# An attention and mixture-of-experts block: the opening's tiles dealt anew, kept outputs added one by one, stores in another order

**Profiler page.** One profiled execution on the slowest core, in us unless ns is written; L12 is line 12 of the kernel. 1 busy time (PEld: TensorE's weight loads), 2 busy tenths in 40 slices (PEclk: granted clock), 3 DMA queues, 4 the chain that ended last, 5 costly groups with the idle time before them and its releaser, 6 DMA issues.

```text
span 332.0 us, 10425 instructions
## 1 busy us (share of the span) xinstructions
PE 288.4 (87%) x3860; PEld 248.9 (75%) x3860; DVE 260.1 (78%) x518; ACT 215.6 (65%) x654; POOL 205.6 (62%) x209
## 2 busy tenths in 40 slices
PE   0789657999999999987999999999999999988740
PEld 0689335666666666666999999999999999976630
DVE  4968899999999999998686786666666666489840
ACT  3843245767777777667677677777777777786420
POOL 1630106787877878770377676776776877634991
PEclk9999969999999999999999999999999999999985
DMA  7999997111111111115123222222222221119922
GB/s 217 260 165 185 158 340 191 45 51 42 51 48 43 47 51 42 44 50 130 26 57 76 72 67 73 66 61 70 77 68 58 74 65 35 33 48 276 291 83 79
DMA packets 44337, 32.48 MB, mean 98 GB/s; under 512 B 3786, under 2 KB 40557, under 8 KB 44288
## 3 DMA queue, kind: packets, MB, share of 16 engines
q1 hardware_dynamic: 39968, 23.36, 31.1%
q0 software_dynamic: 4320, 8.47, 7.8%
HBM read 16.47 MB, written 15.80 MB: 97 GB/s over the span
## 4 chain that ended last, share of the span: by engine, by line
PE 44%; DVE 24%; issue 13%; POOL 7%; DMA 6%; ACT 2%; SPq 1%; POOLq 1%; DVEq 0%
PE t_ps L642 19%; PE y_ps L651 19%; DVE sb_mx L1015 9%; DVE sb_rsum L1036 6%; PE v_ps L634 2%; POOL sb_expert_weights L427 2%; DMA sb_expert_weights<-token_results 2%; POOL sb_acc L434 2%; PE y_ps L479 2%; DMA sb_acc<-in_L_attn_x 2%; DVE sb_probs L1028 1%; DVE sb_rope_products L809 1%; PE t_ps L471 1%; ACT sb_xn L685 1%; DMA slot_rows<-sb_xn,sb_pos 1%
## 5 line engine op out<-in xcount | busy, mean ns | idle before, releaser
L414 POOL DMA_INDIRECT token_results<-sb_ys,sb_xs x71 | 84.7, 1193 | 50.5 <-ACT sb_ys L768 30.3
L761 ACT ACTIVATE sb_hT<-t_ps,sb_wl 128x128 f32<-128x128 f32 x284 | 81.0, 368 | 35.9 <-PE t_ps L642 35.9
L390 POOL DMA_INDIRECT slot_rows<-sb_xn,sb_pos x64 | 61.9, 967 | 28.4 <-issue 17.1
L642 PE MATMUL t_ps<-sb_xsT,sb_wl 128*128 128x128 f32 x568 | 75.1, 276 | 0.0
L1050 DVE COPY sb_wl<-sb_expert_weights 128x1156 f32 x71 | 56.5, 796 | 23.6 <-issue 23.6
L651 PE MATMUL y_ps<-sb_wl,sb_hT 128*128 128x128 f32 x560 | 74.1, 276 | 0.0
L642 PEld LDWEIGHTS t_ps<-sb_xsT,sb_wl 128*128 128x128 f32 x568 | 69.1, 192 | 0.1
L651 PEld LDWEIGHTS y_ps<-sb_wl,sb_hT 128*128 128x128 f32 x560 | 68.2, 192 | 0.2
L740 ACT ACTIVATE sb_probsT<-t_ps 128x1024 f32<-128x1024 f32 x32 | 32.8, 1026 | 19.9 <-PE t_ps L576 19.7
L1028 DVE TENSOR_TENSOR sb_probs<-s_ps,sb_mx 128x1024 f32<-128x1024 f32 x32 | 39.2, 1224 | 1.1
L1015 DVE TENSOR_REDUCE sb_mx<-s_ps 128x16 f32<-128x1024 f32 x32 | 38.9, 1214 | 0.0
(11 more groups left out here) (125 smaller groups left out, 387.0 us busy)
## 6 DMA issues: line engine op xcount, KB each, us to landing
slot_rows<-sb_zeros SPq DMA_DIRECT2D x1, 4680.0 KB, 31.9
sb_xs<-slot_rows SPq DMA_DIRECT2D x36, 130.0 KB, 2.3
sb_expert_weights<-in_L_ffn_w SPq DMA_DIRECT2D x1, 2048.0 KB
sb_expert_weights<-in_L_ffn_w SPq DMA_DIRECT2D x8, 256.0 KB
sb_acc<-in_L_attn_x SPq DMA_DIRECT2D x3, 384.0 KB, 5.7
token_results<-sb_ys,sb_xs POOLq DMA_INDIRECT x71
slot_rows<-sb_xn,sb_pos POOLq DMA_INDIRECT x64, 2.4
sb_acc<-in_L_attn_x SPq DMA_DIRECT2D x2, 320.0 KB, 5.4
```

The source lines that it names most:

```text
L390: pool.indirect_dma_start(xg_dram, bass.IndirectOffsetOnAxis(ap=pos[:, k, t:t + 1], axis=0), xn[:, t, :], None).then_inc(scattered[h], 16)
L414: pool.indirect_dma_start(y_dram, bass.IndirectOffsetOnAxis(ap=xs[:, u, ICOL:ROW].bitcast(I32), axis=0), ys[:, w, :], None, bounds_check=T ...
L642: mm = pe.matmul(t_ps[:, FC * (m % 2) + f, :], wl[:, m % RING, f * P:(f + 1) * P], xsT[:, m % 2, :], start=True, stop=True)
L761: ins = act.activation(hT[:, m % 2, f, :], t_ps[:, FC * (m % 2) + f, :], ACT.Gelu, bias=wl[:, m % RING, W_B1 + f:W_B1 + f + 1])
```

**Timings so far.**

| what | before |
|---|---|
| median of 3 runs | 332.67 us (331.88 to 334.83) |
| the profiled execution | 333.85 us, its span 332.0 us |
| TensorE busy | 288.4 us (87%) |
| VectorE busy | 260.1 us (78%) |
| ScalarE busy | 215.6 us (65%) |
| GpSimd busy | 205.6 us (62%) |
| the chain that ended last, by engine | PE 44%, DVE 24%, issue 13%, POOL 7%, DMA 6% |

**Task.**

```python
x = L0_attn_x                                   # (2, 2048, 128), float32
xn = layernorm(x)                               # over the last axis
attn: qkv = xn @ w_attn.T; 16 heads of 8, chunks of 64 tokens, RoPE on q and k
      p = softmax(q @ k.T / sqrt(8)) within a chunk; y = (p @ v) @ w_proj.T
ffn:  logits = xn @ gate_w + gate_b             # 8 experts
      top 2 of 8, softmax over the two; each expert: gelu(xn @ w1 + b1) @ w2 + b2, hidden 512
out = x + attn(xn) + ffn(xn)
```

**Change tried.** Eight tiles (24 to 31) instead of four are normalised by VectorE, each as soon as its group's statistics are there. TensorE's opening is written out: each group of transposes is issued ahead of the logits of the group before, as before, but the last group of transposes comes ahead of the first projection, and the last two groups of logits after it; a logits matmul has 8 columns instead of 128. VectorE copies the last group of transposes before it multiplies the first projection. GpSimd adds every kept output of tiles 0 to 27 singly: 0 to 22 during the experts, 23 and 24 ahead of the final sums, 25, 26 and 27 between them. The stores go in the order 0, 1, 4, 2, 5, 3, 6.

```diff
--- before.py
+++ after.py
@@ -209,7 +209,6 @@
             sem("qk_done"), sem("sines_done"), sem("prod_done"), sem("sw_done"), sem("rot_done"), sem("km_ready"))
         v_done, vbd_ready, s_done, max_done, sub_done = (
             sem("v_done"), sem("vbd_ready"), sem("s_done"), sem("max_done"), sem("sub_done"))
-        added_early = sem("added_early")
         rsum_done, o_kept, kept_added = sem("rsum_done"), sem("o_kept"), sem("kept_added")
         t_done, pT_ready, y_done, yT_ready, o_done, acc_done = (
             sem("t_done"), sem("pT_ready"), sem("y_done"), sem("yT_ready"), sem("o_done"), sem("acc_done"))
@@ -228,7 +227,7 @@
         lg_ps = y_ps[:, :, :].rearrange("p a c -> p (a c)")
 
         PARTS = (0, 4, 9, 14, 20, 26, TILES)
-        BY_DVE = TILES - 4
+        BY_DVE = TILES - 8
 
 
         def everything(attention, experts, between):
@@ -325,7 +324,7 @@
                 ts = slice(GROUPS[g], GROUPS[g + 1])
                 for k in range(TOP_K):
                     sp.dma_start(got[k][:, ts, :], y_t[k][:, ts, :]).then_inc(got_in[g], 16)
-            for g in range(len(GROUPS) - 1):
+            for g in STORE_ORDER:
                 ts = slice(GROUPS[g], GROUPS[g + 1])
                 if g < FIRST_ADDED:
                     sp.wait_ge(tile_done, ADD_ORDER.index(g) + 1)
@@ -408,30 +407,36 @@
                     turn(pair)
 
 
+            def add_kept(t):
+
+                pool.wait_ge(o_kept, t + 1)
+                pool.tensor_tensor(acc[:, t:t + 1, :], acc[:, t:t + 1, :], kept(slice(t, t + 1)), ALU.add).then_inc(kept_added, 1)
+
             for m in range(SLOT_TILES):
                 u, w = m % XS_RING, m % RING
                 pool.wait_ge(scaled, m + 1)
                 pool.indirect_dma_start(y_dram, bass.IndirectOffsetOnAxis(ap=xs[:, u, ICOL:ROW].bitcast(I32), axis=0),
                                         ys[:, w, :], None, bounds_check=TOP_K * TOKENS - 1,
                                         oob_is_err=False).then_inc(res_out[w], 16)
-                if m % 3 == 2 and m // 3 < ADDED_EARLY:
-                    t = m // 3
-                    pool.wait_ge(o_kept, t + 1)
-                    pool.tensor_tensor(acc[:, t:t + 1, :], acc[:, t:t + 1, :], kept(slice(t, t + 1)), ALU.add).then_inc(added_early, 1)
-
-
-            pool.wait_ge(added_early, ADDED_EARLY)
+                if m % 3 == 2:
+                    add_kept(m // 3)
+
+            add_kept(23)
+            add_kept(24)
             for a, g in enumerate(ADD_ORDER):
                 ts = slice(GROUPS[g], GROUPS[g + 1])
                 pool.wait_ge(got_in[g], 32)
                 pool.tensor_tensor(got[1][:, ts, :], got[0][:, ts, :], got[1][:, ts, :], ALU.add).then_inc(part_done, 1)
                 pool.wait_ge(part_done, a + 1)
-                if g == FIRST_ADDED - 1:
-
-                    pool.wait_ge(o_kept, GROUPS[g + 1])
-                    pool.tensor_tensor(got[1][:, ts, :], got[1][:, ts, :], kept(ts), ALU.add).then_inc(kept_added, 1)
-                    pool.wait_ge(kept_added, 1)
+                if g < FIRST_ADDED:
+
+                    pool.wait_ge(kept_added, GROUPS[g + 1])
                 pool.tensor_tensor(acc[:, ts, :], acc[:, ts, :], got[1][:, ts, :], ALU.add).then_inc(tile_done, 1)
+                if a == 0:
+                    add_kept(25)
+                if a == 1:
+                    add_kept(26)
+                    add_kept(27)
 
 
         @block.tensor
@@ -459,36 +464,50 @@
                 mm.then_inc(sqk_done, 1)
 
             pe.wait_ge(consts_in, 16)
-            for g in range(TILES // 4 + 1):
-                if g < TILES // 4:
-                    if 4 * g < BY_DVE:
-                        pe.wait_ge(xn_ready, 4 * g + 4)
-                    else:
-                        pe.wait_ge(last_xn_ready, 4 * g + 4 - BY_DVE)
-
-                    wait_from(pe, xnT_ready, g - 1)
-                    for u in range(4):
-                        mm = pe.transpose(t_ps[:, 4 * (g % 2) + u, :], xn[:, 4 * g + u, 0:C], ident)
-                    mm.then_inc(xnT_done, 1)
-                if g == 1:
-                    pe.wait_ge(gate_in, 32)
-                if g >= 1:
-                    pe.wait_ge(xnT_ready, g)
-                    for u in range(4):
-                        t = 4 * (g - 1) + u
-                        mm = pe.matmul(lg_ps[:, t * E:t * E + P], xnT[:, t * P:(t + 1) * P], wgate[:, :],
-                                       start=True, stop=True)
-                    mm.then_inc(lg_done, 1)
-                if g == 3:
-
-                    pe.wait_ge(wraw_in, 48)
-                    for s in range(4):
-                        pe.transpose(s_ps[:, s, 0:P], raw[:, s, :], ident)
-                    pe.transpose(s_ps[:, 0, 2 * P:2 * P + E * FC], raw[0:E * FC, 4, :], kc[0:E * FC, K_ID:K_ID + E * FC]).then_inc(wT_done, 1)
-                if g == 6:
-
-                    pe.wait_ge(wT_copied, WT_COPIES)
-                    project(0)
+            def transposes(g):
+
+                if 4 * g < BY_DVE:
+                    pe.wait_ge(xn_ready, 4 * g + 4)
+                else:
+                    pe.wait_ge(last_xn_ready, 4 * g + 4 - BY_DVE)
+
+                wait_from(pe, xnT_ready, g - 1)
+                for u in range(4):
+                    mm = pe.transpose(t_ps[:, 4 * (g % 2) + u, :], xn[:, 4 * g + u, 0:C], ident)
+                mm.then_inc(xnT_done, 1)
+
+            def logits(g):
+
+                pe.wait_ge(xnT_ready, g + 1)
+                for t in range(4 * g, 4 * g + 4):
+                    mm = pe.matmul(lg_ps[:, t * E:(t + 1) * E], xnT[:, t * P:(t + 1) * P], wgate[:, 0:E],
+                                   start=True, stop=True)
+                mm.then_inc(lg_done, 1)
+
+            transposes(0)
+            transposes(1)
+            pe.wait_ge(gate_in, 32)
+            logits(0)
+            transposes(2)
+            logits(1)
+            transposes(3)
+            logits(2)
+
+            pe.wait_ge(wraw_in, 48)
+            for s in range(4):
+                pe.transpose(s_ps[:, s, 0:P], raw[:, s, :], ident)
+            pe.transpose(s_ps[:, 0, 2 * P:2 * P + E * FC], raw[0:E * FC, 4, :], kc[0:E * FC, K_ID:K_ID + E * FC]).then_inc(wT_done, 1)
+            transposes(4)
+            logits(3)
+            transposes(5)
+            logits(4)
+            transposes(6)
+            logits(5)
+            transposes(7)
+            pe.wait_ge(wT_copied, WT_COPIES)
+            project(0)
+            logits(6)
+            logits(7)
 
             def early_values(batches):
 
@@ -826,16 +845,17 @@
                 keep_transposes(i)
                 row_stats(3 + i)
             keep_transposes(3)
-            keep_transposes(4)
-            dve.wait_ge(mshift_ready, len(PARTS) - 1)
             for t in range(BY_DVE, TILES):
+                if t == PARTS[-2]:
+                    keep_transposes(4)
+                dve.wait_ge(mshift_ready, sum(t >= p for p in PARTS))
                 dve.tensor_scalar(xn[:, t, 0:C], acc[:, t, :], rstd[:, t:t + 1], mshift[:, t:t + 1],
                                   ALU.mult, ALU.add).then_inc(last_xn_ready, 1)
             keep_transposes(5)
             keep_transposes(6)
+            keep_transposes(7)
             dve.wait_ge(table_ready, 2)
             sines(0)
-            keep_transposes(7)
             cosines(0)
             swap(0)
 
@@ -1130,9 +1150,9 @@
 
 GROUPS = (0, 4, 12, 22, 28, 30, 31, TILES)
 FIRST_ADDED = 4
-ADDED_EARLY = GROUPS[FIRST_ADDED - 1]
 KEPT = GROUPS[FIRST_ADDED]
 ADD_ORDER = (0, 1, 4, 5, 6, 2, 3)
+STORE_ORDER = (0, 1, 4, 2, 5, 3, 6)
 
 
 _INS = ["L0_attn_x", "L0_attn_w_attn", "L0_attn_w_proj", "L0_ffn_gate_w", "L0_ffn_gate_b",
```

**Predicted.** VectorE's nearly gapless run to the first scatter, then GpSimd's scatters, were taken to carry opening gains through, GpSimd's sums to bound the end. 332.67 - 2.0 - 0.85 - 0.8 gave about 329.0 us; predicted 329.1, range 327.5 to 331.6 us.

**Outcome.** Run time went up by 1.9%.

The changed kernel takes 339.72 us (median, 338.67 to 339.82) against 332.35 us of the kernel before in the same comparison: 1.9% slower, ratio 1.0193, 95% interval 1.0155 to 1.0231. The profiled executions took 339.82 and 333.85 us, their spans are 337.8 and 332.0 us. The profiled execution of the kernel before was one of its longer ones, so the traces show 5.8 us of the 7.4 us between the medians.

A forecast was written before the change was run, and what follows sets the result against it.

The forecast's parts named there:

- Logits with 8 columns should cost TensorE perhaps half: Opening, TensorE: logits matmuls with 8 columns instead of 128 would cost perhaps half; an estimate, as the weight loads stay.
- Minus 2.0 in the opening: Opening, laid end to end on VectorE: logits' addition at about 26.2 us instead of 28.18, a gain that should reach the end.
- Minus 0.85: GpSimd's final sums: the 1.80 us addition of six tiles leaves; tiles 26 and 27, about 0.47 us each, stay.
- Minus 0.8: End, after GpSimd's last sum: two stores instead of four, which took 2.28 us to issue; the large store still must land.
- The way to a slower kernel: Opening: narrow logits keep TensorE at 1.71 us a group through early values, doubling their 5.7 us; about 334 us.

**Why the prediction was wrong.**

The prediction was 329.1 us, 327.5 to 331.6; the kernel took 339.72 us. Three terms were taken off the 332.67 us of the kernel before: 2.0 us in the opening, 0.85 us in GpSimd's sums at the end, and 0.8 us for the stores. The first went by a TensorE that reaches its full rate as before, and there the prediction failed: the logits with 8 columns cost 9.0 us. Without them the rest of the change gives 2.0 us, against the 3.65 us that were forecast.

**The main cause: the logits with 8 columns keep TensorE at the lower of its two rates.** Lengths show the rate, as those of unchanged instructions double at the lower one. In the kernel before, TensorE begins at the lower rate and reaches the full one near 17 us, in the course of transposes and logits with 128 columns. With 8 columns it stays at the lower rate until about 38 us, and every transpose, projection and early value until then takes about twice as long. Putting back the 128 columns, in that one line and with the rest of the change in place, brought the kernel from 339.72 to 330.73 us; giving the kernel before 8 columns and nothing else made it 341.8 us instead of 332.76. With 128 columns in the first three of eight groups the rate rose near 15 us and fell back near 22 us, after two narrow groups and with the granted clock at 0.50 (1.2 GHz of 2.4), and the kernel took 336.85 us. So neither the new order of the opening nor the eight tiles on VectorE did it. Which property of the narrow matmuls holds the rate down was not tried: only their columns were changed. The rise at the end of the low stretch came in the early values, matmuls of 128 columns without gaps. An engine which the profile calls busy without a gap (4.00 of 4.00 us in every stretch from 12 to 36 us of the changed kernel) can still be held at the lower rate. The Trainium skill, in "TensorE: Matmul & The Clock Gate", section "What's actually happening", tells that the lower rate is TensorE's default, which activity releases; the traces agree (four logits of 128 columns take 1.71 us at 12.89 us in the kernel before, and 0.89 us from 17 us on).

**"Logits with 8 columns should cost TensorE perhaps half."** This estimate, which the opening's 2.0 us rested on, failed first. Four logits take 0.85 us instead of 0.89 at the full rate and 1.51 instead of 1.71 at the lower one. The stationary operand of each is a tile of 128 columns, whose load is as long as before; that this load sets the pace is likely, but no run changed it alone. The narrow matmuls would have saved some 0.04 us a group, and they took the full rate away.

**"Minus 2.0 in the opening."** With 128 columns, the new opening adds the logits at 26.96 us instead of 28.18 and begins the scatters at 50.02 us instead of 51.21: 1.2 us sooner, not 2.0. The mechanism (VectorE's idle time filled, the last transposes ahead) was right and over-sized: two of VectorE's waits for late transposes, 0.83 and 0.84 us in the kernel before, were still 0.64 us each. With 8 columns the addition comes 4.94 us late, and the first scatter 6.80 us late, since the early values and the counts behind them run late as well. That a gain or loss in the opening reaches the scatters, the experts and the end held: the results are first loaded 6.69 us late.

**"Minus 0.85" on GpSimd's sums.** The addition of six kept tiles at once, 1.80 us, was to leave the chain and two additions of about 0.47 us to stay. This held in the trace: with the new end alone (kept outputs added singly, stores in the new order, the opening of before) the two took 0.86 us, and the last sum ended 0.84 us sooner. The median of that kernel, 332.4 us against 332.76, can't be told from no change.

**"Minus 0.8" for the stores.** Two stores instead of four were to stand behind the last sum. The size was right and the path wrong. With the new end alone the last store was known to have landed 1.6 us sooner (326.8 us instead of 328.4), which is 0.8 us more than the sum's gain (in the traces it landed 3.7 to 3.8 us after the last sum with the old order and 3.0 to 3.1 us with the new one); but the span ends with GpSimd's closing DRAIN, which reaches 9.03 us from the start of its last sum. In the traces of all six kernels the span ends 7.39 to 7.47 us after that sum, with the stores in either order.

**The way to a slower kernel** that the prediction named, narrow logits that leave TensorE at the rate of the early logits, was the right one. It was priced at about 334 us (its sum gives 334.7), which the stated range left out, and a kernel slower by over 1% had a chance of 0.06. The price stood in the wrong place: the early values were to take twice their 5.7 us, but took 2.7 us more, as the full rate came back in their course. What it lacked was the delay before them: they began 4.96 us late, behind slow transposes, logits and projection.

**What to carry to other kernels.**

Before narrowing a matmul, see how much of its time goes by its columns: here, with another stationary tile for every product, 8 columns instead of 128 saved 0.04 of 0.89 us. In a stretch in which TensorE comes to its full rate, work that looks wasted (here 120 columns of zeros) may be what brings it there; compare the length of an unchanged instruction (here four transposes, 0.44 or 0.95 us) before and after the change. At the end of a program find the last thing that the span waits for before sorting what comes ahead of it.

**What the runs showed of the hardware.**

- The full rate was lost again while TensorE had work most of the time: in the kernel with 128 columns in three of eight groups of logits it was busy 3.66 of 4.00 us from 20 to 24 us, in which the granted clock fell (mean 0.70). With 128 columns in all eight groups it was busy 3.17 us there, and the clock stayed at 1.00.
- Early in an execution the granted clock reads 1.00 also where lengths show half the rate: with 128 columns put back in the changed kernel, four logits took 1.71 us at 12.94 us and 0.89 us later on, both at a reading of 1.00.
- GpSimd's closing DRAIN took 9.03 to 9.04 us in the traces of all six kernels. What it waits for was not tried.
